# Second attention: f32 scores, 64-row context products, and transposes moved in the step

## The chip, the cores and the metric

The kernel runs on one core of one Trainium2 chip. The metric is the device time of one execution in microseconds (us). A core has five engines that matter here: TensorE (PE, matrix products and transposes through the array; its weight loads are listed as PEld), VectorE (DVE), ScalarE (ACT), GpSimd (POOL), and SyncE (SP), which issues most DMAs. Each engine runs its own program in order and waits on semaphores for the others.

## The reference, cut to what matters

The program computes two blocks on 64 sequences of 64 tokens and 256 features: attention, feed-forward, attention, mixture of experts. The change touches the second attention only (layer norm of x comes first, the result is added to x):

```python
q = (hidden_states @ Wq).reshape(B, Sq, H, D)          # H = 16 heads, D = 128
k = (encoder_hidden_states @ Wk).reshape(B, Skv, H, D)  # 64 context rows of 128
v = (encoder_hidden_states @ Wv).reshape(B, Skv, H, D)
q = rmsnorm(q, gq)
k = rmsnorm(k, gk)
scores = jnp.einsum('bqhd,bkhd->bhqk', q, k) * scale
attn = jax.nn.softmax(scores, axis=-1)
out = jnp.einsum('bhqk,bkhd->bqhd', attn, v).reshape(B, Sq, H * D)
return out @ Wo
```

All data is f32. The kernel never forms v: it weighs the raw context with the probabilities and multiplies by the product Wv Wo of each head, made once.

## The kernel before, in words

Four stages run one after another: `attention0`, `ffn0`, `attention1` (the one changed) and `experts1`. `attention1` first prepares weights, then works on T = 32 tiles of 128 tokens (two sequences each), each in 4 chunks of 4 heads: 128 chunks. The work is software-pipelined by hand. Each engine has a function `step(ch, slot)`, called once per chunk; in it stand, in a written order, that chunk's early work and late work of chunks one to five steps back (`ch.back(2)` is the chunk two steps earlier). So that order is each engine's queue.

For a chunk, in the names of the program:

- `project` (PE): keys into PSUM bank `c_b_k` (3 products; each f32 operand is split into a high and a low part, and three products of parts are summed), queries into `c_b_q` (6 products).
- `squares` (ACT), `sum_squares` (DVE), `inverse_norms` (ACT: Ln, then Exp), `normalise_heads` (DVE, into `c_qk`): the rms norm.
- `split_heads` (POOL) with `high_keys` (ACT): `c_qk` into high and low f16 parts, `c_qk_p`. `transpose_heads` (PE) transposes both parts of keys and queries, 16 transposes into `c_b_t`; `copy_heads` (ACT) brings them to `c_qkT`.
- `scores` (PE): for 4 heads and 2 sequences three f16 products, 24 in all; the two sequences write the upper and the lower 64 partitions of bank `c_b_s`. `shift_scores`, `sum_probs` (DVE), `exponent` (ACT), `divide` (POOL): softmax, into `c_pn`.
- `transpose_probs` (PE, bank `c_b_pT`), `copy_probs` (ACT).
- `weigh_context` (PE, bank `c_b_pc`): probabilities times context. A transposed tile holds two heads in its two halves of 64 partitions, so the context is kept twice in `c_ctx_z`, each time with zeros in the other half, and each product runs over all 128 partitions: 4 f32 products, each of which the trace shows as 2 passes.
- `high_contexts` (ACT), `low_contexts` (DVE): split into two parts, `c_pc`; `project_output` (PE): 12 products into `c_b_out`. `add_residual` (DVE) once per tile.
- Once per tile, in the step of chunk 2, `transpose_inputs` (PE) makes the next tile's transposed inputs, which `whole_inputs`, `high_inputs` (ACT) and `low_inputs` (POOL) pass on.

## Time and profile before

| what | value |
|---|---|
| time, median of 3 runs | 1886.65 us (1886.57 to 1887.46) |
| the profiled execution's own time | 1887.11 us |
| its span, first to last instruction | 1885.3 us |
| PE busy in the span | 1707.6 us (91%) |
| DVE, ACT, POOL busy | 1330.1, 1180.1, 941.2 us |
| mean granted TensorE clock | 0.964 |

Times in the profile are from the start of the span. PE's busy time counts a product until its result is out, and products overlap, so what a group of products costs is read from the start of the group to the start of the next. The stage that changes lies at about 770 to 1660 us.

### The profile page before, as it was taken

The page shows a single profiled execution, that of the slowest core. Times are in us where ns is not written, and L with a number is a line of the kernel's source. Part 1 is how long each engine was busy: PE and PEld are TensorE (multiplying, and loading weights), DVE is VectorE, ACT ScalarE, POOL GpSimd, SP SyncE. Part 2 cuts the span into 40 slices and gives each one's busy share as a digit, 9 for nine tenths or more (in the row PEclk, how much of TensorE's full clock was granted, in tenths as well). Part 3 has the DMA queues.
Part 4 walks back from the last instruction along what each step waited for, and adds up shares of the span by engine and source line. Part 5 has one row for each costly group of instructions (what it writes and reads, how often), then busy time and mean ns, then how long its engine had stood idle before and what let it go on. Part 6 is the DMA issues. An engine that isn't in the chain of part 4 may idle for free. (4 is left out here: it accounts for less than half of the span.)

```text
span 1885.3 us, 48984 instructions
## 1 busy us (share of the span) xinstructions
PE 1707.6 (91%) x17338; PEld 1427.5 (76%) x17338; DVE 1330.1 (71%) x3023; ACT 1180.1 (63%) x2175; POOL 941.2 (50%) x887
## 2 busy tenths in 40 slices
PE   4888888876999999589999999999999999979998
PEld 3666666664888887578888888888888888868665
DVE  5999999986444444568787787878778788766333
ACT  3777777773322232368888888888888888756222
POOL 2677777763100000156666666666666666506566
PEclk8899999987999999889999999999999999999999
DMA  5000000003200000230000000000000000013442
GB/s 164 6 6 6 6 6 6 5 2 97 87 1 0 0 0 0 84 96 9 14 14 14 12 9 14 14 14 7 14 14 14 14 7 15 7 27 129 135 124 81
DMA packets 68035, 59.89 MB, mean 32 GB/s; under 512 B 16506, under 2 KB 63998, under 8 KB 67328
## 3 DMA queue, kind: packets, MB, share of 16 engines
q1 hardware_dynamic: 62688, 46.39, 8.5%
q0 software_dynamic: 5280, 12.61, 2.0%
q8 instruction: 41, 0.67, 0.2%
q14 instruction: 26, 0.21, 0.0%
HBM read 42.16 MB, written 18.65 MB: 32 GB/s over the span
## 5 line engine op out<-in xcount | busy, mean ns | idle before, releaser
L1443 POOL TENSOR_TENSOR c_qk_p<-c_qk,c_zero 128x512 f16<-128x512 f32 x128 | 133.3, 1041 | 268.9 <-PE c_b_t L1215 149.0
L1310 ACT COPY c_qkT<-c_b_t 128x1024 f16<-128x1024 f16 x256 | 255.6, 999 | 0.0
L1364 DVE TENSOR_REDUCE c_ssq<-c_sq 128x4 f32<-128x512 f32 x256 | 173.6, 684 | 84.2 <-ACT c_sq L1293 80.7
L1253 PEld LDWEIGHTS c_b_out<-c_wm,c_pc 128*128 128x128 f32 x1536 | 198.3, 188 | 19.6 <-DVE c_pc L1393 5.8
L1253 PE MATMUL c_b_out<-c_wm,c_pc 128*128 128x256 f32 x1536 | 204.3, 282 | 5.1 <-DVE c_pc L1393 3.3
L1202 PE MATMUL c_b_q<-c_wq,c_xT 128*128 128x512 f32 x768 | 202.9, 400 | 0.0
L1371 DVE SCALAR_TENSOR_TENSOR c_qk<-c_b_k,c_inv,c_gain 128x128 f32<-128x128 f32 x512 | 144.2, 344 | 83.1 <-ACT c_inv L1300 83.1
L1202 PEld LDWEIGHTS c_b_q<-c_wq,c_xT 128*128 128x128 f32 x768 | 147.0, 191 | 35.5
L841 ACT ACTIVATE b_sg<-b_gate 128x512 f32<-128x512 f32 x64 | 38.3, 599 | 191.8 <-PE b_gate L779 191.7
L1244 PE MATMUL c_b_pc<-c_probT,c_ctx_z 128*128 128x128 f32 x1024 | 147.3, 287 | 9.2 <-issue 5.1
L1445 POOL TENSOR_TENSOR c_qk_p<-c_qk,c_qk_p 128x512 f16<-128x512 f32 x128 | 151.1, 1181 | 0.0
L1447 POOL TENSOR_TENSOR c_qk_p<-c_qk,c_qk_p 128x512 f16<-128x512 f32 x128 | 149.8, 1170 | 0.0
L1089 POOL MEMSET c_ctx_z<- 128x1024 uint32 x1 | 1.0, 952 | 294.2 <-POOLq L656 294.2
L616 POOL TENSOR_TENSOR a_probT<-a_probT_f,a_probT 128x1024 f16<-128x1024 f32 x64 | 136.7, 2136 | 12.6 <-ACT a_probT L396 12.6
L1305 ACT CAST c_qk_p<-c_qk 128x512 f16<-128x512 f32 x128 | 79.2, 619 | 99.1 <-DVE c_qk L1371 99.0
L1244 PEld LDWEIGHTS c_b_pc<-c_probT,c_ctx_z 128*128 128x128 f32 x1024 | 123.9, 191 | 20.5 <-issue 8.1
L1215 PE MATMUL c_b_t<-c_id,c_qk_p 128*128 128x128 f16 x2048 | 136.1, 220 | 0.0
L1197 PE MATMUL c_b_k<-c_wk,c_xT 128*128 128x512 f32 x384 | 122.8, 428 | 8.8 <-DVE c_qk L1373 6.6
L1215 PEld LDWEIGHTS c_b_t<-c_id,c_qk_p 128*128 128x128 f16 x2048 | 125.9, 98 | 1.9 <-POOL c_qk_p L1447 0.4
L921 DVE TENSOR_TENSOR b_hid<-b_up,b_sg 128x512 f32<-128x512 f32 x64 | 44.2, 691 | 90.3 <-PE b_up L779 79.6
L604 POOL TENSOR_TENSOR a_rot<-a_rot_c,a_rot_s 128x512 f32<-128x512 f32 x32 | 40.6, 1269 | 119.8 <-DVE a_rot_s L502 119.7
L392 ACT COPY a_probT_f<-b_pT 128x1024 f32<-128x1024 f32 x64 | 64.6, 1009 | 53.2 <-PE b_pT L279 53.2
(295 smaller groups left out, 4519.5 us busy)
## 6 DMA issues: line engine op xcount, KB each, us to landing
expert_rows_in<-blank_row SPq DMA_DIRECT2D x39, 128.5 KB, 2.8
d_ring<-expert_rows_in SPq DMA_DIRECT2D x39, 128.5 KB, 2.2
x_sb<-in_x SPq DMA_DIRECT2D x4, 1024.0 KB, 8.7
c_ctx_z<-in_ctx SPq DMA_DIRECT2D x64, 64.0 KB, 2.3
token_base<-x_sb SPq DMA_DIRECT2D x8, 512.0 KB, 3.0
a_ctx<-in_ctx SPq DMA_DIRECT2D x32, 64.0 KB, 1.8
next_weights<-in_L_xattn_Wo SPq DMA_DIRECT2D x1, 2048.0 KB, 8.2
next_weights<-in_L_xattn_Wq SPq DMA_DIRECT2D x1, 2048.0 KB, 11.4
```

The source lines that it names most:

```text
L616: pool.tensor_tensor(probT[:, h, 1, :, :].rearrange("p i n -> p (i n)"), probT_f[:, h, :], probT[:, h, 0, :, :].rearrange("p i n -> p (i n)"),
L1197: mm = pe.matmul(b_k[:, :], xT[a][:, KD * P:KD * P + P], wk[b][:, cols], start=(m == 0), stop=(m == 2))
L1202: mm = pe.matmul(b_q[:, :], xT[a][:, k * P:(k + 1) * P], wq[b][:, k, cols], start=(m == 0), stop=(m == 3 * KD - 1))
L1215: mm = pe.transpose(b_t[i][:, at:at + P // 2].bitcast(F16), qk_p[:, ch.c % 2, i, part, h * HD1:(h + 1) * HD1], id16[:, :])
L1244: mm = pe.matmul(out, ctx_z[:, slot, hp, b, :], probT[:, :, b * SEQ:(b + 1) * SEQ], start=True, stop=True)
L1253: mm = pe.matmul(b_out[:, 0:D], pc[a][:, h, :], wm[b][:, ch.c * CH + h, :], start=(ch.c == 0 and h == 0 and m == 0), stop=(ch.c == CHUNKS ...
L1310: act.copy(qkT[:, i, :, :, :].rearrange("p a h n -> p (a h n)"), b_t[i][:, :].bitcast(F16)).then_inc(s["t_used"], 1)
L1364: dve.tensor_reduce(ssq[:, i * CH:(i + 1) * CH], sq[:, i, :].rearrange("p (h d) -> p h d", d=HD1), AX.X, ALU.add).then_inc(s["ssq_done"], 1)
L1371: last = dve.scalar_tensor_tensor(out=qk[:, 1, at], in0=b_k[:, at], scalar=inv[:, CH + h:CH + h + 1], in1=gain[:, :], op0=ALU.mult, op1=AL ...
L1443: pool.tensor_tensor(high[:, 0], qk[:, 0, :], zero[:, :].broadcast_to([P, CH * HD1]), ALU.add).then_inc(s["q_high"], 1)
L1445: pool.tensor_tensor(low[:, 1], qk[:, 1, :], high[:, 1], ALU.subtract).then_inc(s["part_split"], 1)
L1447: pool.tensor_tensor(low[:, 0], qk[:, 0, :], high[:, 0], ALU.subtract).then_inc(s["part_split"], 1)
```

## The change

Five things change in `attention1`; nothing else does.

1. Scores in f32: `split_heads` and `high_keys` go, `c_qk` is transposed directly (8 f32 transposes in place of 16 f16), and each score is one f32 product (8 in place of 24). The gain of the norms moves from DVE into the ACT copy of the transposed keys (`copy_keys`). The norm of the keys is now one DVE instruction in place of four, and sums, Ln, Exp and norms signal for keys and queries apart.
2. Context products over 64 rows: `c_ctx_k` has no zeros; the products of the two halves read the two halves of the partitions and write two PSUM banks, `pc_heads[0]` and `pc_heads[1]`. The transposed probabilities `b_pT` now lie in the first of these banks, so `transpose_probs` has a new wait, for the low split of the chunk before (`pc_split`).
3. The order in each engine's step. `transpose_heads` runs in the chunk's own step, near its end, `transpose_probs` last; scores come one step later, no longer two.
4. `c_pc` has two buffers.
5. In the preparation a POOL memset, a DVE cast of the identity and SP's wait for the memset go; the gains are loaded as one number per partition.

```diff
-        gain = sb("c_gain", [P, HD1])
+        gain = sb("c_gain", [P, 2])
...
-        ctx_z = sb("c_ctx_z", [P, 2, 2, 2, CD])
+        ctx_k = sb("c_ctx_k", [P, 2, 2, CD])
...
-        qk_p = sb("c_qk_p", [P, 2, 2, 2, CH * HD1], F16)
-        qkT = sb("c_qkT", [P, 2, 2, CH, P], F16)
-        zero = sb("c_zero", [P, 1])
+        qkT = sb("c_qkT", [P, 2, CH, P])
...
-        pc = [sb(f"c_pc{i}", [P, CH, P], F32R) for i in range(2)]
-        b_q, b_k, b_s, b_pT, b_pc, b_out = (ps("c_b_" + n) for n in ("q", "k", "s", "pT", "pc", "out"))
+        pc = [sb(f"c_pc{i}", [P, 2, CH, P], F32R) for i in range(2)]
+        b_q, b_k, b_s, b_out = (ps("c_b_" + n) for n in ("q", "k", "s", "out"))
         b_t = [ps(f"c_b_t{i}") for i in range(2)]
-        names = ("zero_set", "xT_whole", "xT_high", "xT_split", "qk_done", "sq_done", "ssq_done", "lns_done", "inv_done",
-                 "norm_done", "k_high", "q_high", "part_split", "t_done", "t_used", "s_done", "max_done", "sub_done", "exp_done",
+        b_pc = ps("c_b_pc", (P, 2 * BANK))
+
+        half = CH // 2 * P
+        b_pT = b_pc[:, half:2 * half]
+        pc_heads = [b_pc[:, 0:half], b_pc[:, 3 * half:4 * half]]
+        pc_both = b_pc[:, :].rearrange("p (g r) -> p g r", g=4)[:, 0:4:3, :].rearrange("p e (i n) -> p e i n", i=CH // 2)
+
+        def both_heads_of_pair(tile):
+            return tile.rearrange("p (i e) n -> p e i n", e=2)
...
-                have(pe, s["norm_done"], 2 * ch.n)
+                have(pe, s["norm_done"], 2 * ch.n - 1)
...
+                have(pe, s["norm_done"], 2 * ch.n)
...
-                if ch.c == 1 and before(ch.t, T - 1):
-                    have(pe, s["xT_whole"], ch.t + 2)
                 for i in (1, 0):
-                    have(pe, s["part_split"], 2 * ch.n + 2 - i)
+                    have(pe, s["norm_done"], 2 * ch.n + 2 - i)
                     have(pe, s["t_used"], 2 * ch.n - i)
-                    for part in range(2):
-                        for h in range(CH):
-                            at = (part * CH + h) * (P // 2)
-                            mm = pe.transpose(b_t[i][:, at:at + P // 2].bitcast(F16), qk_p[:, ch.c % 2, i, part, h * HD1:(h + 1) * HD1], id16[:, :])
+                    if i == 0 and ch.c == CHUNKS - 2 and before(ch.t, T - 1):
+                        have(pe, s["xT_whole"], ch.t + 2)
+                    for h in range(CH):
+                        mm = pe.transpose(b_t[i][:, h * P:(h + 1) * P], qk[:, i, h * HD1:(h + 1) * HD1], ident[:, :])
...
-                        for m, (x, y) in enumerate(SPLITS):
-                            mm = pe.matmul(b_s[seq, h * SEQ:(h + 1) * SEQ], qkT[:, 0, x, h, seq], qkT[:, 1, y, h, seq], start=(m == 0), stop=(m == 2))
+                        mm = pe.matmul(b_s[seq, h * SEQ:(h + 1) * SEQ], qkT[:, 0, h, seq], qkT[:, 1, h, seq], start=True, stop=True)
...
+                have(pe, s["pc_split"], ch.n)
...
-                for hp in range(2):
-                    for b in range(2):
-                        out = b_pc[:, :].rearrange("p (i e b q) -> p i e b q", i=CH // 2, e=2, b=2)[:, :, hp, b, :]
-                        mm = pe.matmul(out, ctx_z[:, slot, hp, b, :], probT[:, :, b * SEQ:(b + 1) * SEQ], start=True, stop=True)
+                for b in range(2):
+                    for hp in range(2):
+                        rows, seq = slice(hp * SEQ, (hp + 1) * SEQ), slice(b * SEQ, (b + 1) * SEQ)
+                        out = pc_heads[hp].rearrange("p (i b q) -> p i b q", i=CH // 2, b=2)[:, :, b, :]
+                        mm = pe.matmul(out, ctx_k[rows, slot, b, :], probT[rows, :, seq], start=True, stop=True)
...
-                if ch.back(2).real:
-                    transpose_heads(ch.back(2))
                 if ch.real:
                     project(ch)
+                if ch.back(1).real:
+                    scores(ch.back(1))
+                if ch.back(3).real:
+                    weigh_context(ch.back(3), slot if ch.c >= 3 else 1 - slot)
+                if ch.c == CHUNKS - 2 and before(ch.t, T - 1):
+                    transpose_inputs(ch.t + 1, 1 - slot)
                 if ch.back(4).real:
                     project_output(ch.back(4))
-                if ch.back(3).real:
-                    transpose_probs(ch.back(3))
-                if ch.c == CHUNKS - 2 and before(ch.t, T - 1):
-                    transpose_inputs(ch.t + 1, 1 - slot)
+                if ch.real:
+                    transpose_heads(ch)
                 if ch.back(2).real:
-                    scores(ch.back(2))
-                if ch.back(3).real:
-                    weigh_context(ch.back(3), slot if ch.c >= 3 else 1 - slot)
+                    transpose_probs(ch.back(2))
 
             steps(pe, step, TAIL)
...
+            def inverse_norms(ch, i):
+                heads = slice(i * CH, (i + 1) * CH)
+                have(act, s["ssq_done"], 2 * ch.n + 2 - i)
+                act.activation(lns[:, heads], ssq[:, heads], ACT.Ln, bias=eps_col[:, 0:1], scale=1.0 / HD1).then_inc(s["lns_done"], 1)
...
+            def copy_keys(ch):
+                have(act, s["t_done"], 2 * ch.n + 1)
                 have(act, s["s_done"], ch.n)
-                act.copy(qkT[:, i, :, :, :].rearrange("p a h n -> p (a h n)"), b_t[i][:, :].bitcast(F16)).then_inc(s["t_used"], 1)
+                act.activation(qkT[:, 1, :, :].rearrange("p h n -> p (h n)"), b_t[1][:, :], ACT.Copy, scale=gain[:, 0:1]).then_inc(s["t_used"], 1)
+
+            def copy_queries(ch):
+                have(act, s["t_done"], 2 * ch.n + 2)
+                act.copy(qkT[:, 0, :, :].rearrange("p h n -> p (h n)"), b_t[0][:, :]).then_inc(s["t_used"], 1)
...
+                have(act, s["m_used"], ch.n - 1)
+                act.copy(both_heads_of_pair(pc[0][:, ch.c % 2, :, :]), pc_both).then_inc(s["pc_high"], 1)
...
-                if ch.back(4).real:
-                    high_contexts(ch.back(4))
-                if ch.back(3).real:
-                    exponent(ch.back(3))
-                if ch.back(2).real:
-                    copy_heads(ch.back(2), 1)
                 if ch.real:
-                    squares(ch)
-                if ch.back(2).real:
-                    copy_heads(ch.back(2), 0)
-                if ch.real:
-                    inverse_norms(ch)
-                if ch.back(3).real:
-                    copy_probs(ch.back(3))
-                if ch.c == CHUNKS - 2 and before(ch.t, T - 1):
-                    whole_inputs(ch.t + 1)
+                    squares(ch, 1, b_k)
+                    squares(ch, 0, b_q)
+                    inverse_norms(ch, 1)
                 if ch.c == CHUNKS - 1 and before(ch.t, T - 1):
                     high_inputs(ch.t + 1)
                 if ch.real:
-                    high_keys(ch)
+                    inverse_norms(ch, 0)
+                if ch.back(3).real:
+                    high_contexts(ch.back(3))
+                if ch.c == CHUNKS - 2 and before(ch.t, T - 1):
+                    whole_inputs(ch.t + 1)
+                if ch.real:
+                    copy_keys(ch)
+                    copy_queries(ch)
+                if ch.back(1).real:
+                    exponent(ch.back(1))
+                if ch.back(2).real:
+                    copy_probs(ch.back(2))
 
             steps(act, step, TAIL)
...
+            def normalise_heads(ch, i, bank):
+                have(dve, s["inv_done"], 2 * ch.n + 2 - i)
+                have(dve, s["t_done"], 2 * ch.n - i)
+                dve.tensor_tensor(qk[:, i, :].rearrange("p (h d) -> p h d", d=HD1), bank[:, :].rearrange("p (h d) -> p h d", d=HD1),
+                                  inv[:, i * CH:(i + 1) * CH].unsqueeze(2).broadcast_to([P, CH, HD1]), ALU.mult).then_inc(s["norm_done"], 1)
...
-                if ch.back(4).real:
-                    low_contexts(ch.back(4))
+                if ch.real:
+                    sum_squares(ch, 1)
+                    sum_squares(ch, 0)
+                if ch.real:
+                    normalise_heads(ch, 1, b_k)
+                    normalise_heads(ch, 0, b_q)
                 if ch.back(3).real:
-                    sum_probs(ch.back(3))
-                if ch.back(5).real and ch.back(5).c == CHUNKS - 1:
-                    add_residual(ch.back(5).t)
-                if ch.real:
-                    sum_squares(ch)
-                    normalise_heads(ch)
-                if ch.back(2).real:
-                    shift_scores(ch.back(2))
+                    low_contexts(ch.back(3))
+                if ch.back(1).real:
+                    shift_scores(ch.back(1))
+                    sum_probs(ch.back(1))
+                if ch.back(4).real and ch.back(4).c == CHUNKS - 1:
+                    add_residual(ch.back(4).t)
                 if ch.c == 1 and before(ch.t, T - 1) and not is_first(ch.t):
...
-            def split_heads(ch):
-
-                high, low = (qk_p[:, ch.c % 2, :, part, :] for part in range(2))
-                have(pool, s["norm_done"], 2 * ch.n + 2)
-                have(pool, s["t_done"], 2 * ch.n - 2)
-                pool.tensor_tensor(high[:, 0], qk[:, 0, :], zero[:, :].broadcast_to([P, CH * HD1]), ALU.add).then_inc(s["q_high"], 1)
-                have(pool, s["k_high"], ch.n + 1)
-                pool.tensor_tensor(low[:, 1], qk[:, 1, :], high[:, 1], ALU.subtract).then_inc(s["part_split"], 1)
-                have(pool, s["q_high"], ch.n + 1)
-                pool.tensor_tensor(low[:, 0], qk[:, 0, :], high[:, 0], ALU.subtract).then_inc(s["part_split"], 1)
...
-                if ch.back(3).real:
-                    divide(ch.back(3))
                 if ch.c == CHUNKS - 1 and before(ch.t, T - 1):
                     low_inputs(ch.t + 1)
-                if ch.real:
-                    split_heads(ch)
+                if ch.back(1).real:
+                    divide(ch.back(1))
```

Program order of PE in one ordinary step (not that of chunk 2) in the steady part; one row is one group of products, `x` the count in the program. Before:

```order
L1215 MATMUL c_b_t<-c_id,c_qk_p 128x128 x16
L1197 MATMUL c_b_k<-c_wk,c_xT 128x512 x3
L1202 MATMUL c_b_q<-c_wq,c_xT 128x512 x6
L1253 MATMUL c_b_out<-c_wm,c_pc 128x256 x12
L1232 MATMUL c_b_pT<-ident_sb,c_pn 128x128 x2
L1225 MATMUL c_b_s<-c_qkT 64x64 x24
L1244 MATMUL c_b_pc<-c_probT,c_ctx_z 128x2x64 x4
```

And of the change (its own line numbers):

```order
L1200 MATMUL c_b_k<-c_wk,c_xT 128x512 x3
L1206 MATMUL c_b_q<-c_wq,c_xT 128x512 x6
L1226 MATMUL c_b_s<-c_qkT 64x64 x8
L1247 MATMUL c_b_pc<-c_probT,c_ctx_k 128x2x64 x4
L1256 MATMUL c_b_out<-c_wm,c_pc 128x256 x12
L1217 MATMUL c_b_t<-ident_sb,c_qk 128x128 x8
L1234 MATMUL c_b_pc<-ident_sb,c_pn 128x128 x2
```

The head transposes (`c_b_t`) stood first and were of the chunk two steps back; they now stand last but one and are of the chunk that is projected at the step's start. The last row is `transpose_probs`, whose bank is now part of `c_b_pc`.

Program order of DVE in an ordinary step, from the sums of squares on (`REGISTER_ALU` is loop bookkeeping). Before:

```order
L1364 TENSOR_REDUCE c_ssq<-c_sq 128x4
L31 REGISTER_ALU
L1364 TENSOR_REDUCE c_ssq<-c_sq 128x4
L31 REGISTER_ALU
L1371 SCALAR_TENSOR_TENSOR c_qk<-c_b_k,c_inv,c_gain 128x128 x4
L1373 TENSOR_TENSOR c_qk<-c_b_q,c_inv 128x512
L1379 TENSOR_REDUCE c_mx<-c_b_s 128x4
L31 REGISTER_ALU
L1382 TENSOR_TENSOR c_prob<-c_b_s,c_mx 128x256
L1393 TENSOR_TENSOR c_pc<-c_b_pc,c_pc 128x512
L1386 TENSOR_REDUCE c_den<-c_prob 128x4
L1389 RECIPROCAL c_rden<-c_den 128x4
```

And of the change:

```order
L1364 TENSOR_REDUCE c_ssq<-c_sq 128x4
L31 REGISTER_ALU
L1364 TENSOR_REDUCE c_ssq<-c_sq 128x4
L1369 TENSOR_TENSOR c_qk<-c_b_k,c_inv 128x512
L1369 TENSOR_TENSOR c_qk<-c_b_q,c_inv 128x512
L1390 TENSOR_TENSOR c_pc<-c_b_pc,c_pc 128x2x2x128
L1375 TENSOR_REDUCE c_mx<-c_b_s 128x4
L1378 TENSOR_TENSOR c_prob<-c_b_s,c_mx 128x256
L1382 TENSOR_REDUCE c_den<-c_prob 128x4
L1385 RECIPROCAL c_rden<-c_den 128x4
```

`low_contexts` (`c_pc`) moved from behind the shift of the scores to right behind the norm of the queries, and the four keys' norms became one row.

## Rows read from the trace of the kernel before

**Rows 1.** The page's slices: busy tenths of PE, and the granted clock.

```profile
PE   4888888876999999589999999999999999979998
PEclk8899999987999999889999999999999999999999
```

**Rows 2.** Busy time of the engines in a stretch of the steady part.

```profile
core 0: us, PE busy (x) PEld busy (x) DVE busy (x) ACT busy (x) POOL busy (x), PEclk, DMA share, GB/s
850.00:950.00 100.00, 99.09 (x1096) 87.18 (x1096) 80.59 (x196) 80.92 (x160) 62.46 (x65) 1.00 0.04 11
```

**Rows 3.** PE's timeline: start us, duration us, engine, line, operation, tiles, count.

```profile
1105.32 0.41 PE L1188 MATMUL c_b_t<-ident_sb,c_xln 128*128 128x128 f32 x2
1105.56 0.27 PE L1189 MATMUL c_b_t<-ident_sb,c_ctx 128*128 128x128 f32 x1
1105.76 0.57 PE L1225 MATMUL c_b_s<-c_qkT 128*64 128x64 f16 x24
1106.27 1.16 PE L1244 MATMUL c_b_pc<-c_probT,c_ctx_z 128*128 128x128 f32 x8
1107.26 1.06 PE L1215 MATMUL c_b_t<-c_id,c_qk_p 128*128 128x128 f16 x16
1108.13 0.94 PE L1197 MATMUL c_b_k<-c_wk,c_xT 128*128 128x512 f32 x3
1108.90 1.56 PE L1202 MATMUL c_b_q<-c_wq,c_xT 128*128 128x512 f32 x6
1110.31 1.59 PE L1253 MATMUL c_b_out<-c_wm,c_pc 128*128 128x256 f32 x12
1111.73 0.38 PE L1232 MATMUL c_b_pT<-ident_sb,c_pn 128*128 128x128 f32 x2
1112.06 0.58 PE L1225 MATMUL c_b_s<-c_qkT 128*64 128x64 f16 x24
```

**Rows 4.** PE's timeline: the output products of chunks 1 and 122 (counted from 0).

```profile
833.24 1.58 PE L1253 MATMUL c_b_out<-c_wm,c_pc 128*128 128x256 f32 x12
...
1631.00 1.57 PE L1253 MATMUL c_b_out<-c_wm,c_pc 128*128 128x256 f32 x12
```

**Rows 5.** Waits, 850 to 1400 us: total us, times, longest.

```profile
PEld c_b_s L1225 <- ACT c_qkT L1310: 10.6, 62, 0.2
```

**Rows 6.** PE's timeline in the first attention: two groups of f32 work.

```profile
344.85 1.07 PE L279 MATMUL b_pT<-ident_sb,a_prob 128*128 128x128 f32 x8
...
399.77 0.66 PE L240 MATMUL b_vo<-a_wv,a_xcT 128*64 128x128 f32 x8
```

**Rows 7.** ACT's timeline in the step of rows 3; in brackets idle time and releaser.

```profile
1107.46 0.59 ACT L1324 CAST c_pc<-c_b_pc 128x512 fp32r<-128x512 f32 x1
...
1110.51 0.60 ACT L1293 ACTIVATE c_sq<-c_b_q 128x512 f32<-128x512 f32 x1 [0.41 <-PE c_b_q L1202]
1111.00 1.00 ACT L1310 COPY c_qkT<-c_b_t 128x1024 f16<-128x1024 f16 x1
1111.89 0.31 ACT L1297 ACTIVATE c_lns<-c_ssq,eps_col 128x8 f32<-128x8 f32 x1
1112.23 0.21 ACT L1300 ACTIVATE c_inv<-c_lns 128x8 f32<-128x8 f32 x1
```

**Rows 8.** DVE's timeline in the same step.

```profile
1106.69 0.68 DVE L1373 TENSOR_TENSOR c_qk<-c_b_q,c_inv 128x512 f32<-128x512 f32 x1
1107.29 0.42 DVE L1379 TENSOR_REDUCE c_mx<-c_b_s 128x4 f32<-128x256 f32 x1
...
1108.16 0.68 DVE L1393 TENSOR_TENSOR c_pc<-c_b_pc,c_pc 128x512 fp32r<-128x512 f32 x1
...
1111.14 0.69 DVE L1364 TENSOR_REDUCE c_ssq<-c_sq 128x4 f32<-128x512 f32 x1 [0.32 <-ACT c_sq L1293]
1112.48 1.13 DVE L1371 SCALAR_TENSOR_TENSOR c_qk<-c_b_k,c_inv,c_gain 128x128 f32<-128x128 f32 x4 [0.66 <-ACT c_inv L1300]
```

**Rows 9.** DVE's and PE's timelines in the stage's tail, where PE waits for DVE.

```profile
1648.08 0.69 DVE L1393 TENSOR_TENSOR c_pc<-c_b_pc,c_pc 128x512 fp32r<-128x512 f32 x1 [0.83 <-ACT c_pc L1324]
...
1648.83 1.69 PE L1253 MATMUL c_b_out<-c_wm,c_pc 128*128 128x256 f32 x12 [0.51 <-DVE c_pc L1393]
```

More of the change, by code:

```diff
@@ L1078, in _ @@
                 dve.wait_ge(s["g_in"], 32)
[L1079 removed]
+                dve.tensor_tensor(gain[:, 0:1], gain[:, 0:1], gain[:, 1:2], ALU.mult).then_inc(s["g_set"], 1)
                 low_queries(0)
@@ L1302, in high_keys, with squares @@
-            def high_keys(ch):
-                have(act, s["norm_done"], 2 * ch.n + 1)
-                have(act, s["t_done"], 2 * ch.n - 3)
-                act.copy(qk_p[:, ch.c % 2, 1, 0, :], qk[:, 1, :]).then_inc(s["k_high"], 1)
-            def copy_heads(ch, i):
-                have(act, s["t_done"], 2 * ch.n + 2 - i)
+            def squares(ch, i, bank):
+                have(act, s["qk_done"], 2 * ch.n + 2 - i)
+                have(act, s["ssq_done"], 2 * ch.n - i)
+                act.activation(sq[:, i, :], bank[:, :], ACT.Square).then_inc(s["sq_done"], 1)
```

68 lines of the change are left out of this document (21 added, 47 removed).

## The prediction

> **What bounds the kernel now.** I read the page's slices first: PE is busy nine tenths or more in all the slices of the second attention but its first, and its granted clock is at the full 2.4 GHz level there throughout [rows 1]. In a stretch of 100 us in its steady part PE is busy 99, DVE 80.6, ACT 80.9 and POOL 62.5 [rows 2]. So the stage is paced by PE, and what a step costs is what PE's groups cost from start to start. For an ordinary step that is, from PE's timeline [rows 3]: head transposes 0.87 (1107.26 to 1108.13), keys 0.77, queries 1.41, output products 1.42, transposed probabilities 0.33, scores 0.51 (1105.76 to 1106.27), context products 0.99 (1106.27 to 1107.26): 6.30 us. The input transposes add 0.44 in one step of four (1105.32 to 1105.76), so 6.41 in the mean. The real pace, over 121 steps between two output groups, is (1631.00 - 833.24)/121 = 6.593 us [rows 4]. The 0.18 between are holes: the largest wait listed is that of the scores for ACT's copy of the transposed heads, 10.6 us in 62 waits [rows 5]. The stage holds 128 steps, so 0.1 us per step is 12.8 us of the kernel, and the other engines count only through loops that PE must wait for.
>
> **The change on PE.** Keys, queries, output products and transposed probabilities stay as they are: 0.77 + 1.41 + 1.42 + 0.33 = 3.93.
> Head transposes: 8 f32 in place of 16 f16. In the first attention a group of 8 f32 transposes of this shape is 1.07 wide from start to last end [rows 6], the 16 of now 1.06 [rows 3]. So 0.88 in place of 0.87.
> Scores: 8 f32 products in place of 24 f16. An f32 product shows as two passes (the context products are 4 in the code and 8 in rows 3), so 16 passes with 64 moving columns, written alternately to the two halves of the partitions. The trace has no such shape; the nearest is the value product of the first attention, f32, also in alternating halves, 8 passes of 128 columns, so the same number of columns in all: 0.66 wide [rows 6], against 0.57 for the 24 now [rows 3]. I take 0.51 + 0.09 = 0.60. From below, 0.51 (nothing lost); from above, 16 passes one behind the other at the pace of the context products (0.99/8 = 0.12), 1.98.
> Context products: still 8 passes of 128 columns, now pairs over two halves of the rows with outputs in two banks. If the halves run side by side as column halves do, the group is as wide as the value product's, 0.66 in place of 1.16: 0.99 - 0.50 = 0.49. If they don't, 0.99 stays. I take 0.49, because the value product is the same number of passes of the same width and type; only the axis that is halved differs.
> PE's step is then 3.93 + 0.88 + 0.60 + 0.49 = 5.90, and 6.34 in the step with input transposes.
> One thing speaks against this sum. Where the array goes over to column halves, the row shows a little lost time: the scores start 0.20 after the last input transpose, which follows its neighbour at 0.12 [rows 3]. The change has three such passages per step (whole to columns, columns to rows, rows to whole) where there were two, so I allow up to 0.1, which is within the wait found below.
> The Trainium skill, TensorEngine Tiling (Array Packing), section Key Properties, says that changing the tiling mode drains TensorE. The rows agree as far as the 0.08 goes; taken at its dearest, a whole transpose of 0.27 [rows 3] for the third passage, the rule would give steps of 6.17 and 6.61 and a time of about 1847 us.
>
> **The loop that the new order closes.** Transposes now stand in the step in which their heads are projected, so PE's own wait for the norms counts. From the moment PE is done with issuing the queries (1110.31 in rows 3), the rows of before give the lags: squares start +0.20 (1110.51) [rows 7], sum of squares +0.63 (1111.14) [rows 8], Ln +0.75 (1111.89), Exp +0.34 (1112.23) [rows 7], a norm +0.25 (1112.48) [rows 8]: 2.17. The keys' share of all this is hidden. Their norm fits on DVE between: sum 0.69 and norm 0.68, each 0.08 overlapped with the next (1106.69 + 0.68 against 1107.29), make 1.21 of the 1.34 from sum to norm [rows 8]. Their Ln and Exp (0.31 + 0.21) run while DVE sums the queries. Without that cover each would add its whole length. The queries' norm occupies DVE 0.60; then comes `low_contexts`, 0.68 [rows 8]. PE follows DVE by 0.06 (1648.08 + 0.69 to 1648.83) [rows 9].
> So the query transposes may start at 2.17 + 0.68 + 0.06 = 2.91. PE itself reaches them after scores, context, output and key transposes: 0.60 + 0.49 + 1.42 + 0.44 = 2.95. No wait there. They end at 3.39. But `transpose_probs`, last in the step, waits for the low split: 2.17 + 0.60 + 0.68 + 0.06 = 3.51. That is the new wait, 0.12 us; behind it in PE's queue stand the next chunk's keys and queries, and so all that follows. The loop is 3.51 + 0.33 + 0.77 + 1.41 = 6.02 us, a little over PE's own 5.90. In the step with input transposes PE's 6.34 is longer and the wait is gone.
> `high_contexts` on ACT must be out before the low split: it comes behind the queries' Exp at about 2.13 and takes 0.59 [rows 7], so it ends near 2.65, 0.12 ahead of the split's start at 2.77; a two-bank read that is slower than this would show at once.
> ACT behind it: copies of keys and queries, which end at about 4.3 (they wait for PE's transposes), exponent and copy of the probabilities to about 5.2. The next keys' squares could start at 4.8 and take 0.6, the next queries' squares at 6.2. So ACT has some 0.4 in hand; this is what would be late next.
>
> **What else moves, at no cost.** ACT's two copies of 1.00 become two of about 0.59 (same elements per partition as the split of the contexts) [rows 7], the gain rides in one of them, a cast goes, Ln and Exp come twice: less work on an engine busy 81%. DVE's four norms of the keys, 1.13 [rows 8], become one of 0.68. POOL loses three of its four operations per chunk. The second buffer of `c_pc` takes the wait for the output products off ACT; it is not waited for in the steady part now. The preparation loses a few short instructions. Fill and drain of the pipeline I leave as they are, within 5 us.
>
> **The sum.** Three steps of 6.02 and one of 6.34: 6.10 in place of 6.593, 0.493 less. 128 times that is 63 us. From the profiled execution's own 1887.1 (its span is 1885.3, the median of the runs 0.5 lower): 1824 us.
>
> **The rivals.**
> A. The row halves do not run side by side: context products stay 0.99, PE's step is 6.40, with input transposes 6.84, mean 6.51. The loop no longer shows. 0.08 x 128 = 11: about 1876. For it: no f32 row halves stand in the rows that I lean on. Against: the column halves do overlap.
> B. The loop is longer than the rows say: it has six hand-overs between engines that I took at the shortest lags seen. If each costs 0.06 more, as PE's follow-up of DVE costs in itself, the loop is 6.38 and also covers the long step: 0.21 x 128 = 27, about 1860. Against: the lags in the sum are all measured on the same pairs of engines.
> C. The clock. In the first attention, where PE is busy in eight tenths, slices show 0.8 and 0.9 of the clock [rows 1]. If PE's new waits and shorter groups bring that into this stage, a tenth of some 780 us is lost: about 1900, slower. Against: PE would be busy in about 97% of a step.
> D, on the other side: the score products do not pair. Each of the 16 passes then costs 0.12, the group 1.98, PE's step 7.28 and 7.72: mean 7.39, 0.80 x 128 = 102 more, about 1989. It decides from a group of 1.18 on, where the mean PE step reaches 6.593. For it: no row shows f32 passes of 64 columns, and 1.18 is only twice what I take. Against: the 24 f16 products of now in the same halves take 0.51, which they could not one behind the other at such a price, and the f32 value product pairs.
>
> **How the numbers follow.** The forecast has 0.65, with a range of its own from 1806 (a mean step of 5.96: PE alone at 5.85, without the loop's wait and with cheaper scores, and 0.11 for the input transposes) to 1845. B has 0.12, A 0.13, C 0.04, D 0.04, and 0.02 is left for no change at all. From 1806 to 1870 lie the forecast and most of B; with A's near edge that is 8 in 10. A measurement of this kernel can tell 0.2%, 4 us, from no change. Faster: forecast, A, B: 0.90. Slower: C and D: 0.08.
>
> **What would show it.** After: output groups 6.02 apart, 6.34 in every fourth step; the context group about 0.5 from start to next start, the score group about 0.6; PE waiting about 0.1 before `transpose_probs`, released by DVE's `c_pc`; no wait of the query transposes beyond some hundredths; the clock at 1.00 from 820 us on. A context group near 1.0 is A; waits of PE above 0.3 a step, for `c_qk` or `c_pc`, are B. The prediction is wrong if the score group is over 1 us or if ACT, not PE, is found at the end of each step.

## The result, and the profile after

The changed kernel takes 1824.17 us (median of 4 runs, 1822.66 to 1825.62) against 1886.92 us for the kernel before (4 runs on the same chip, 1886.57 to 1887.46): a ratio of 0.9668, 95% interval 0.9656 to 0.9681, 62.75 us less. The forecast was 1824. The total is met more closely than its parts: the step came out 0.08 us longer than forecast and the ends of the stage 10 to 12 us shorter.

Slices and busy time of the changed kernel, to be read against [rows 1, 2]:

```profile
PE   4788888887899999869999999999999999989998
PEclk9899999997899999989999999999999999999999
```

```profile
850.00:950.00 100.00, 100.00 (x912) 84.94 (x910) 79.28 (x157) 71.80 (x186) 14.49 (x21) 1.00 0.06 14
```

PE is now busy without a gap (100.00 of 100 us, before 99.09) at the full granted clock; ACT has gone from 80.92 to 71.80, POOL from 62.46 to 14.49. So PE paces each step even more strictly than before. One ordinary step on PE's timeline, from one key product to the next; what a group costs is its start to the next start:

```profile
1107.99 0.94 PE L1200 MATMUL c_b_k<-c_wk,c_xT 128*128 128x512 f32 x3
1108.77 1.57 PE L1206 MATMUL c_b_q<-c_wq,c_xT 128*128 128x512 f32 x6
1110.27 0.69 PE L1226 MATMUL c_b_s<-c_qkT 128*64 128x64 f32 x16
1110.88 0.72 PE L1247 MATMUL c_b_pc<-c_probT,c_ctx_k 64*128 64x128 f32 x8
1111.53 1.70 PE L1256 MATMUL c_b_out<-c_wm,c_pc 128*128 128x256 f32 x12
1113.07 1.04 PE L1217 MATMUL c_b_t<-ident_sb,c_qk 128*128 128x128 f32 x8
1113.94 0.38 PE L1234 MATMUL c_b_pc<-ident_sb,c_pn 128*128 128x128 f32 x2
1114.08 0.48 PE L1200 MATMUL c_b_k<-c_wk,c_xT 128*128 128x512 f32 x1
```

| group | before [rows 3] | forecast | measured |
|---|---|---|---|
| keys, queries | 0.77 + 1.41 | 0.77 + 1.41 | 0.78 + 1.50 |
| scores | 0.51 | 0.60 | 0.61 |
| context products | 0.99 | 0.49 | 0.65 |
| output products | 1.42 | 1.42 | 1.54 |
| head transposes | 0.87 | 0.88 | 0.87 |
| transposed probabilities | 0.33 | 0.33 | 0.14 |
| sum | 6.30 | 5.90 | 6.09 |

The pace over 121 steps is read from the output groups that answer to [rows 4]:

```profile
820.84 1.69 PE L1256 MATMUL c_b_out<-c_wm,c_pc 128*128 128x256 f32 x12
...
826.91 1.69 PE L1256 MATMUL c_b_out<-c_wm,c_pc 128*128 128x256 f32 x12
...
1574.84 1.70 PE L1256 MATMUL c_b_out<-c_wm,c_pc 128*128 128x256 f32 x12
```

(1574.84 - 826.91)/121 = 6.181 us, against 6.593 before and 6.10 forecast: 0.412 less per step, 121 x 0.412 = 50 us (128 x 0.412 = 53 where I had 63). The rest of the gain lies at the ends. The output group of chunk 1 starts at 826.91, before at 833.24: 6.3 us. From chunk 122 to the last output product the changed kernel takes 20.6 us (1574.84 to 1595.46), the kernel before 29.4 (1631.00 to 1660.38): 8.8 us. Together that is 65 us, as the spans of the two profiled executions have it (1820.8 against 1885.3); the medians of the runs differ by 62.75. The last output group before, and the last rows of the stage now:

```profile
1658.70 1.68 PE L1253 MATMUL c_b_out<-c_wm,c_pc 128*128 128x256 f32 x12 [1.40 <-DVE c_pc L1393]
```

```profile
1591.65 0.71 PE L1247 MATMUL c_b_pc<-c_probT,c_ctx_k 64*128 64x128 f32 x8 [0.46 <-ACT c_probT L1321]
1592.30 3.16 PE L1256 MATMUL c_b_out<-c_wm,c_pc 128*128 128x256 f32 x24
```

The last two chunks' output products stand in one run of 24, and nothing waits between them: in the new order a chunk's low split stands one step ahead of its output products, and two buffers allow it. Behind chunk 122 PE waits 2.0 us in all (0.60, 0.96 and 0.46 in its timeline), before 5.5 (1.75, 0.51, 1.40, 0.46 and 1.40). Both tails have five output groups behind the last keys, but the new one has one group of scores and one of head transposes less there.

The wait that I expected before `transpose_probs` is not there. PE was done with issuing the queries 0.10 before the scores' 1110.27 (a gap that the next part explains), at 1110.17. On DVE the low split follows the queries' norm:

```profile
1112.29 0.69 DVE L1369 TENSOR_TENSOR c_qk<-c_b_q,c_inv 128x512 f32<-128x512 f32 x1
1112.90 0.68 DVE L1390 TENSOR_TENSOR c_pc<-c_b_pc,c_pc 128x512 fp32r<-128x512 f32 x1
```

It ends at 1113.58, 3.41 behind the queries; the forecast had 3.45 without the hand-over. But PE came to the probability transposes only at 1113.94, 3.77 behind the queries, where I had 3.39. The loop was right; PE was later than it.

### The profile page after: what moved, and what is told of

Same layout as the page of the kernel before. It is cut to its first block and busy times, and to the rows that moved or that the text cites. A ratio compares the mean times of both kernels' runs of the same rounds, so it can differ in the third digit from the quotient of the medians.

```text
span 1820.8 us, 43782 instructions
## 1 busy us (share of the span) xinstructions
PE 1660.9 (91%) x15290; PEld 1365.5 (75%) x15290; DVE 1283.0 (70%) x2638; ACT 1065.9 (59%) x2303; POOL 522.3 (29%) x501
## 5 line engine op out<-in xcount | busy, mean ns | idle before, releaser
L1439 POOL TENSOR_TENSOR c_pn<-c_prob,c_rden 128x256 f32<-128x256 f32 x128 | 78.6, 614 | 644.6 <-DVE c_rden L1385 644.6
L1308 ACT ACTIVATE c_qkT<-c_b_t,c_gain 128x512 f32<-128x512 f32 x128 | 88.0, 688 | 107.7 <-PE c_b_t L1217 107.7
L1217 PE MATMUL c_b_t<-ident_sb,c_qk 128*128 128x128 f32 x1024 | 133.8, 273 | 5.7 <-DVE c_qk L1369 5.6
L1217 PEld LDWEIGHTS c_b_t<-ident_sb,c_qk 128*128 128x128 f32 x1024 | 114.6, 141 | 7.9 <-DVE c_qk L1369 7.9
L1295 ACT ACTIVATE c_sq<-c_b_q 128x512 f32<-128x512 f32 x128 | 76.4, 597 | 73.4 <-PE c_b_q L1206 73.4
L1300 ACT ACTIVATE c_lns<-c_ssq,eps_col 128x4 f32<-128x4 f32 x256 | 75.4, 295 | 35.6 <-DVE c_ssq L1364 32.0
L1247 PE MATMUL c_b_pc<-c_probT,c_ctx_k 64*128 64x128 f32 x1024 | 91.6, 298 | 1.4 <-ACT c_probT L1321 1.4
L1390 DVE TENSOR_TENSOR c_pc<-c_b_pc,c_pc 128x512 fp32r<-128x512 f32 x128 | 87.2, 681 | 3.7 <-ACT c_pc L1326 3.7
L1226 PE MATMUL c_b_s<-c_qkT 128*64 128x64 f32 x2048 | 87.8, 228 | 0.6 <-ACT c_qkT L1312 0.6
L1369 DVE TENSOR_TENSOR c_qk<-c_b_k,c_inv 128x512 f32<-128x512 f32 x128 | 87.8, 686 | 0.5
```

The source lines that it names most:

```text
L1217: mm = pe.transpose(b_t[i][:, h * P:(h + 1) * P], qk[:, i, h * HD1:(h + 1) * HD1], ident[:, :])
L1226: mm = pe.matmul(b_s[seq, h * SEQ:(h + 1) * SEQ], qkT[:, 0, h, seq], qkT[:, 1, h, seq], start=True, stop=True)
L1247: mm = pe.matmul(out, ctx_k[rows, slot, b, :], probT[rows, :, seq], start=True, stop=True)
L1308: act.activation(qkT[:, 1, :, :].rearrange("p h n -> p (h n)"), b_t[1][:, :], ACT.Copy, scale=gain[:, 0:1]).then_inc(s["t_used"], 1)
L1369: dve.tensor_tensor(qk[:, i, :].rearrange("p (h d) -> p h d", d=HD1), bank[:, :].rearrange("p (h d) -> p h d", d=HD1), inv[:, i * CH:(i + ...
L1390: dve.tensor_tensor(low, pc_both, high.bitcast(F32), ALU.subtract).then_inc(s["pc_split"], 1)
```

## The experiments

**What a passage costs.** The table shows where the 0.19 went: the context products, and two groups that the change does not touch (queries and output products); the transposed probabilities got 0.19 back. Of this, 0.10 is the gap ahead of the scores, which now stands in the queries; the other 0.08 comes from the keys, which now follow these transposes and start 0.03 behind the last transpose where transposes follow one another at 0.11. The context products, the queries and the output products are all neighbours of a passage between whole and halved array. Read pass by pass in the trace of the changed kernel (start to next start, in us, medians of the steps from 850 to 1500 us; the two passes of a pair count as one; usual is the spacing within the group that is left, or on the second line of a passage within the one that is entered):

```
last query pass -> first score pair     0.326   usual 0.232   +0.09
first -> second score pair              0.107   usual 0.058   +0.05
last score pair -> first context pair   0.158   usual 0.058   +0.10
first -> second context pair            0.214   usual 0.112   +0.10
last context pair -> first output pass  0.208   usual 0.112   +0.10
first -> second output pass             0.231   usual 0.118   +0.11
```

So a passage shows in two places: a gap of 0.10 ahead of the first pass of the new group, and a longer way from its first pass to its second. Together 0.14 into columns, 0.20 into rows, 0.21 back to the whole array: 0.55 per step for three passages. To measure it by itself, three runs add one small product ahead of the queries, which overwrite its result:

```diff
                 have(pe, s["norm_done"], 2 * ch.n)
+                pe.matmul(b_q[:, 0:64], ident[:, :], ident[:, 0:64], start=True, stop=True)
+                pe.matmul(b_q[0:64, 0:64], ident[:, 0:64], ident[:, 0:64], start=True, stop=True)
+                pe.matmul(b_q[:, 0:64], ident[0:64, :], ident[0:64, 0:64], start=True, stop=True)
```

One of the three lines stands in each: whole array, columns, rows. Control: 

> The changed kernel with one more f32 product per step, 128 rows by 128 columns of the array with 64 moving columns, just ahead of the query products, into the bank that these overwrite (nothing of the result changes). It stays in the whole array, so it is the control of the next two: two passes of about 0.055 us each, 0.11 per step, 14 us: about 1838 us by every theory; less if a hole takes it in.

Columns: 

> The same extra product as in the control, but on half of the columns (64) of the array, so that two passages between whole and halved array are added per step and nothing else. Theory (about 0.18 us a passage): the control's 0.11 plus 0.36, so 46 us above the control, about 1884 us. Rival, the forecast's allowance (at most 0.1 for a passage, with 0.08 as the rows of before showed it): 20 to 26 us above the control, about 1858 to 1864 us. If passages are free: as the control.

Rows, put on record after these two were measured: 

> The extra product of the earlier two runs on half of the rows (64) of the array, ahead of the query products. The control on the whole array took 1850.8 us, the one on half of the columns 1877.6. Theory (a passage costs the same whichever axis is halved, about 0.11 us): as the columns, 1874 to 1881 us. Rival (going to row halves is dearer than to column halves, 0.18 each): about 1896 us. If row halves are free to enter: about 1851 us.

Measured: control 1850.76 us (ratio to before 0.9808, 0.979 to 0.9827), columns 1877.61 (0.9952, 0.9936 to 0.9969), rows 1897.27 (1.0052, 1.0035 to 1.0069). Key group, extra product and queries in the three timelines:

```profile
1107.43 0.95 PE L1200 MATMUL c_b_k<-c_wk,c_xT 128*128 128x512 f32 x3
1108.21 0.33 PE L1203 MATMUL c_b_q<-ident_sb 128*128 128x64 f32 x2
1108.35 1.65 PE L1207 MATMUL c_b_q<-c_wq,c_xT 128*128 128x512 f32 x6
```

```profile
1102.92 0.95 PE L1200 MATMUL c_b_k<-c_wk,c_xT 128*128 128x512 f32 x3
1103.80 0.33 PE L1203 MATMUL c_b_q<-ident_sb 128*64 128x64 f32 x2
1104.05 1.66 PE L1207 MATMUL c_b_q<-c_wq,c_xT 128*128 128x512 f32 x6
```

```profile
1106.14 0.95 PE L1200 MATMUL c_b_k<-c_wk,c_xT 128*128 128x512 f32 x3
1107.02 0.43 PE L1203 MATMUL c_b_q<-ident_sb 64*128 64x64 f32 x2
1107.38 1.67 PE L1207 MATMUL c_b_q<-c_wq,c_xT 128*128 128x512 f32 x6
```

The keys last 0.78 in the control and 0.88 in the other two: the gap of 0.10 again. The extra product then takes 0.14, 0.25 and 0.36. In whole runs two passages cost 26.85 us with columns (0.21 per step, 0.105 each) and 46.51 with rows (0.36, 0.18 each). So the columns cost about what the rival had (20 to 26 us above the control; its 1858 to 1864 start from a control at 1838), the 46 us of the first theory fell, and an equal price for both fell with the rows. But the control hides a part: it cost 26.6 us and not 14, 0.21 per step, its two passes of 0.055 and 0.10 by which the wide queries behind so short a product come late. In the other two runs this lateness and the way back to the whole array lie over each other. With it two passages by way of columns are 0.21 + 0.10 = 0.31, against 0.14 + 0.21 = 0.35 from the table, and by way of rows 0.36 + 0.10 = 0.46 against 0.20 + 0.21 = 0.41. The table's prices hold within 0.05. (0.21 and 0.36 are measured; that the lateness lies inside them is read from the timelines.)

The Trainium skill, TensorEngine Tiling (Array Packing), section Key Properties, says that a change of the tiling mode drains TensorE; the gap of 0.10 at all three passages agrees. What PE's weight loads (PEld) do there shows where the time goes. The first rows are from the run with full rows, described next, in which context and output products both use the whole array; the others are from the changed kernel, with the passage from rows back to the whole array between the two groups:

```profile
1105.17 0.28 PE L1249 MATMUL c_b_pc<-c_probT,c_ctx_z 128*128 128x128 f32 x1
1105.17 0.30 PEld L1258 LDWEIGHTS c_b_out<-c_wm,c_pc 128*128 128x128 f32 x2
1105.20 0.36 PE L1258 MATMUL c_b_out<-c_wm,c_pc 128*128 128x256 f32 x1
```

```profile
1111.32 0.28 PE L1247 MATMUL c_b_pc<-c_probT,c_ctx_k 64*128 64x128 f32 x2
1111.53 0.19 PEld L1256 LDWEIGHTS c_b_out<-c_wm,c_pc 128*128 128x128 f32 x1
1111.53 0.39 PE L1256 MATMUL c_b_out<-c_wm,c_pc 128*128 128x256 f32 x1
```

Without a passage the next group's first load starts with the last pass of the old group. Across a passage it starts only with its own first pass, 0.20 later. So it is at all three passages of the changed kernel: the load starts 0.325, 0.150 and 0.200 behind the start of the last pass (medians), and between its groups on the whole array within 0.02. The price is weights that are not loaded ahead across a passage. TensorE: Matmul & The Clock Gate, section LDWEIGHTS (loading the stationary operand), of the Trainium skill gives a load of weights as columns/1.2 ns, an estimate of 0.053 us for 64 columns and 0.107 for 128. The trace lists the loads longer, at 0.137 for the scores (64 columns) and 0.187 and 0.188 for context and output products (128), as far apart as the estimates are. The part behind the first pass goes with them: 0.05, 0.10 and 0.11. The columns alone do not set it: the loads of the input transposes, 128 columns too, are listed at 0.140, and these pay 0.06 (0.165 in place of 0.109) where they follow the context products in every fourth step.

**The parts undone.** Full rows again:

```diff
-                        mm = pe.matmul(out, ctx_k[rows, slot, b, :], probT[rows, :, seq], start=True, stop=True)
+                        mm = pe.matmul(out, ctx_z[:, slot, hp, b, :], probT[:, :, seq], start=True, stop=True)
```

> The changed kernel with its context products put back to 128 rows with half of them zeros (the result is the same); the two banks, the two buffers and the order stay. Theory (a change between whole and halved array costs about 0.18 us each time; the trace of after shows 0.10 us before and 0.10 us behind the first pass): the context group goes from 0.645 to about 0.99, the output group from 1.52 back to about 1.42, so +0.25 us per step, 128 x 0.25 = 32 us: about 1856 us. Rival 1, the size of the forecast (the row halves save 0.50 per step and the passage is nearly free): +0.50 per step, about 1888 us. Rival 2 (PE is not what ends the steps any more): about 1824 us.

Measured: 1853.16 us (0.9825, 0.9806 to 0.9844), 29.0 above the changed kernel, 0.23 per step. The theory holds in its sum: the row halves save half of their 8 passes by pairing and pay for one more passage. It does not hold in its parts: the context products take 0.91 here and not 0.99, the output products 1.51 and not 1.42, because the first output pass starts 0.03 behind the last context pass and the second another 0.20 later. From the last context pass to the second output pass it is 0.23, the usual two spacings (0.112 + 0.118), against 0.44 in the changed kernel: 0.21 for the way back to the whole array, once more.

The order of the halves:

```diff
-                for b in range(2):
-                    for hp in range(2):
+                for hp in range(2):
+                    for b in range(2):
```

> The changed kernel with the two loops of the context products exchanged: both products of the upper 64 rows first, then both of the lower 64, in place of alternating halves. Theory (only neighbours in PE's queue run side by side): the four passes of a half stand one behind the other at about 0.105 us, only the middle ones pair; the context group grows by up to 0.44 and the run to at most 1824 + 56 = 1880 us; with the middle neighbours paired some 0.3 per step, about 1862 us. Rival (PE looks ahead over more than one product and pairs halves in any order): 1824 us.

Measured: 1824.05 us (0.9667, 0.9649 to 0.9685). The theory falls: in either order the 8 passes start as four pairs, 0.11 apart. In the extra product on rows the two passes of one product start 0.16 apart, so a pair is hardly that; this speaks for the rival, but which passes form a pair the trace does not name.

One buffer:

```diff
-                have(act, s["m_used"], ch.n - 1)
+                have(act, s["m_used"], ch.n)
```

(and `c_pc` with one slot). 

> The changed kernel with one buffer for the context halves in place of two. Theory: ACT's high half must then wait for the output products of the chunk before (they end 1.5 us behind the context products), the low half on DVE follows, and transpose_probs, last in PE's step, waits for it: output group done, +0.06 and 0.57 on ACT, 0.68 on DVE, against 0.88 of head transposes, so about 0.5 to 0.6 us of waiting per step, 128 x 0.55 = 70 us: about 1895 us, the gain gone. Rival (the prediction's wording, that the second buffer is not waited for in the steady part): 1824 us.

Measured: 1947.73 us (1.0321, 1.0304 to 1.0339), 123.6 above the changed kernel, 0.97 per step: more than all that the change gains. Waits from 850 to 1400 us, and PE's rows of one step:

```profile
ACT c_pc L1326 <- PE c_b_out L1256: 87.4, 78, 1.6
DVE c_pc L1390 <- ACT c_pc L1326: 79.1, 78, 1.5
PE c_b_pc L1234 <- DVE c_pc L1390: 38.6, 58, 0.7
```

```profile
1107.53 1.03 PE L1217 MATMUL c_b_t<-ident_sb,c_qk 128*128 128x128 f32 x8
1109.24 0.41 PE L1234 MATMUL c_b_pc<-ident_sb,c_pn 128*128 128x128 f32 x2 [0.68 <-DVE c_pc L1390]
```

The chain is the expected one (output products, high half, low half, `transpose_probs`), the price was not: from the end of the output products to the transposes it is 1.71 us where the expectation's terms make 1.31, since ACT starts 0.26 behind the output products in place of 0.06, and PE's 0.14 behind DVE was left out. 0.83 of the 1.71 is beyond the transposes' 0.88. In the step with input transposes PE waits ahead of the head transposes instead, for ACT's copy of the input transposes (15.7 us in 19 steps).

Probability transposes early:

```diff
+                if ch.back(3).real:
+                    transpose_probs(ch.back(3))
                 if ch.back(1).real:
                     scores(ch.back(1))
...
-                if ch.back(2).real:
-                    transpose_probs(ch.back(2))
```

(and ACT's `copy_probs` likewise). 

> The changed kernel with the probability transposes put back ahead of the scores and context products of the same chunk, and ACT's copy of them behind the squares of the queries. Theory (the copy is then between two neighbouring groups of PE): squares of the queries start 0.25 behind the queries and take 0.60, the copy 0.40, the hand-over to PE 0.15, so the probabilities are there 1.4 us behind the queries, and PE gets to the context products after 0.17 + 0.62 = 0.79: 0.6 us of waiting per step, some 77 us, about 1900 us. Rival (the place in the step is free, since the loop is not what ends it): 1824 us.

Measured: 1845.72 us (0.9782, 0.9766 to 0.9799), 21.6 above the changed kernel. The place matters, at a third of my price. PE and ACT there:

```profile
1110.08 0.38 PE L1234 MATMUL c_b_pc<-ident_sb,c_pn 128*128 128x128 f32 x2
1110.39 0.69 PE L1226 MATMUL c_b_s<-c_qkT 128*64 128x64 f32 x16
1111.19 0.71 PE L1247 MATMUL c_b_pc<-c_probT,c_ctx_k 64*128 64x128 f32 x8
```

```profile
1110.77 0.37 ACT L1321 COPY c_probT<-c_b_pc 128x256 f32<-128x256 f32 x1
```

The copy ends at 1111.14, 1.06 behind the queries and not 1.4, so the scores last 0.80 in place of 0.61.

**The parts done alone, on the kernel before.** Row halves alone ("matmul" lines as in the changed kernel, `b_pT` in the context bank):

> The kernel before with the 64-row context products alone (two banks, probability transposes beside them); scores, order and single buffers as before. Theory (the second part of the change is worth what undoing it cost, 29 us, because one more passage eats half of the saved passes): about 1858 us. Rival, the forecast's size (0.50 per step): about 1823 us. If it needs the new order to be worth anything: 1887 us.

f32 scores alone (24 f16 products, 16 f16 transposes and all splits out):

> The kernel before with f32 scores alone: f32 transposes, 8 score products in f32 instead of 24 in f16, the copies and splits into f16 halves gone; order, context products and buffers as before. Theory (PE paces, and PE's groups hardly change): head transposes +0.01, scores +0.06 to +0.10, less what PE waited for the copies of the heads (of 0.18 us of holes per step): between -0.1 and +0.1 per step, 1874 to 1900 us, about 1887. Rival (the halves on ACT, DVE and POOL were the price, and taking them off is what made the changed kernel fast): clearly faster, under 1860 us.

Both, in the old order with one buffer:

> The kernel before with both the f32 scores and the 64-row context products, but in the old order of the step and with one buffer for the context halves. Each edit alone took 19 and 21 us off. Theory 1 (the row halves alone lost some of their worth to a new wait of the probability transposes for POOL's division, because POOL was still splitting heads; with the splits gone the full 29 us come out): about 1837 us, and no wait for c_pn. Theory 2 (they simply add): about 1847 us. Theory 3 (the order and the second buffer are worth nothing in the end): 1824 us, as the changed kernel.

Measured: 1868.07 us (0.9896, 0.988 to 0.9913), 1866.01 (0.9889, 0.9872 to 0.9905) and 1831.97 (0.9717, 0.9697 to 0.9737): 19, 21 and 54.6 us off. The first two came out on neither side's number: the row halves 10 us dearer than the theory, the scores 21 us better. The scores' run has a pace of 6.456 us ((1610.74 - 829.58)/121), 0.137 less per step, though its score products are dearer: with the splits gone the holes close, and PE's listed waits from 850 to 1400 us are one of 0.3 us. The third is nearest to theory 1, and its mechanism shows. In the run with the row halves alone PE waits for POOL's division, which stands behind POOL's splits of the heads:

```profile
PEld c_b_pc L1241 <- POOL c_pn L1462: 18.6, 53, 0.5
PE c_b_pc L1241 <- POOL c_pn L1462: 7.6, 39, 0.3
```

With the splits gone, PE's waits in the same stretch come down to one row of 0.3 us, and the row halves are worth more than alone: 1866.01 - 1831.97 = 34 us. The pace of the third run is 6.188 us per step ((1577.29 - 828.50)/121, from the output groups of the same chunks), the changed kernel's 6.181. So the new order and the second buffer together give nothing per step. They give the 7.8 us at the ends: from chunk 122 on the third run needs 27.2 us, with PE waiting 0.39, 1.41 and 1.41 us for the low half between its last output groups, where the changed kernel needs 20.6.

**Fewer passages.** If passages are what is left, they can be shared. Two chunks' scores and context products in every second step:

```diff
+                if ch.c % 2 == 0:
+                    for back in (2, 1):
+                        if ch.back(back).real:
+                            scores(ch.back(back))
+                    for back in (5, 4):
+                        if ch.back(back).real:
+                            weigh_context(ch.back(back), (slot - (ch.c - back) // CHUNKS) % 2)
```

> The changed kernel with scores and context products of two chunks one behind the other in every second step, so that PE goes over to column halves, to row halves and back once in two steps; for that the scores come one and the context products one or two steps later, the head transposes between the next keys and queries, probability transposes into the keys' transposing bank, and the pipeline has two more steps at its end. Theory (a passage to or from columns costs 0.105 us, to or from rows 0.18, as the extra products measured): 0.105 + 0.18 + 0.18 = 0.47 per two steps, 0.23 per step, 30 us; the two more steps at the end give back about 4: about 1798 us. Rival 1 (the loop through the norms, or ACT, ends the steps as soon as PE is shorter): 1824 us or more. Rival 2 (the passages overlap with other waits): 1815 to 1828 us.

Measured: 2159.33 us (1.1439, 1.142 to 1.1458). Rival 1, far worse than I had thought:

```profile
850.00:950.00 100.00, 77.20 (x594) 63.65 (x595) 54.86 (x111) 51.31 (x129) 10.34 (x15) 0.89 0.04 11
```

```profile
PE c_b_t L1226 <- ACT c_probT L1335: 104.8, 63, 2.3
```

```profile
1108.19 0.42 ACT L1330 ACTIVATE c_prob<-c_prob 128x256 f32<-128x256 f32 x1 [1.67 <-DVE c_prob L1396]
1108.51 0.58 ACT L1309 ACTIVATE c_sq<-c_b_k 128x512 f32<-128x512 f32 x1
1108.99 0.36 ACT L1335 COPY c_probT<-c_b_t 128x256 f32<-128x256 f32 x1
```

```profile
1109.50 1.06 PE L1226 MATMUL c_b_t<-ident_sb,c_qk 128*128 128x128 f32 x8 [2.16 <-ACT c_probT L1335]
```

The two groups together did become shorter (1.08 + 1.09 for two chunks, 1111.89 to 1114.06, against 2 x 1.26). But the probabilities' copy stood on ACT behind the exponent, which waits for DVE, and the next keys' squares; PE's next transposes waited for the copy, and no engine was busy more than 77%. With PE idle a fifth of the time the mean granted clock of the stretch is 0.89, so part of it ran at the 1.2 GHz level: what rival C of the prediction feared, here behind real waits of PE.

Rows first:

```diff
-                if ch.back(1).real:
-                    scores(ch.back(1))
                 if ch.back(3).real:
                     weigh_context(ch.back(3), slot if ch.c >= 3 else 1 - slot)
+                if ch.back(1).real:
+                    scores(ch.back(1))
```

> The changed kernel with the context products ahead of the scores in PE's step, so that the passages go whole, rows, columns, whole instead of whole, columns, rows, whole; nothing else. Theory (a passage is paid once by the group entered, between its first two passes, 0.05 us for columns and 0.105 for rows, and once by the gap in front of the next group, 0.07 to 0.10 behind columns, 0.10 to 0.12 behind rows, as the extra products showed; the dearest one is from columns straight to rows): entering rows from the whole array and the whole array from columns saves up to 0.09 us per step, 0 to 11 us: 1813 to 1824 us, about 1818. Rival 1 (the price belongs to the pair of groups and not to the order): 1824 us. Rival 2 (the probabilities' copy, now needed 0.6 us earlier, is late): above 1824 us, with a wait of the context products for ACT's copy in the trace.

Measured: 1825.26 us (5 runs, 0.9675, 0.9661 to 0.9688). No gain. The trace shows the same six prices in the other order (0.327 and 0.213 into rows, 0.208 and 0.107 into columns, 0.158 and 0.231 back to the whole array): each belongs to the group that is entered, and so the sum does not depend on the order.

## Why the prediction was right, and where it was not

- **PE bounds, and the sum is made on PE.** Right: the measured step is PE's sum, 6.09 and 6.34 with input transposes, and the largest waits listed for other engines cost nothing. That 6.34 was forecast too is luck: the input transposes add 0.25 and not 0.44, which held the gap ahead of the scores a second time (an ordinary step has it in the transposed probabilities).
- **Head transposes 0.88, scores 0.60.** Right (0.87, 0.61). Rival D is out: the f32 score products pair, and a pair starts every 0.058 us.
- **Context products 0.49.** The step that failed, in size: 0.65. The pairing is as forecast (four pairs 0.112 apart; rival A is out), but 0.49 was taken from a group that I read without its neighbours. The group is 0.72 wide and not 0.66, as rows cost 0.05 more to enter than the columns of the value product, and behind it 0.10 of gap stands ahead of the output products, where the kernel before went on within the whole array.
- **"I allow up to 0.1" for three passages.** The same miss from the other side. The 0.08 in the rows of before was one of two places at which a passage shows; three now cost 0.55. The old two were already inside [rows 3], some 0.3 in all (0.10 of gap in the transposed probabilities, 0.02 and 0.10 in the scores, 0.10 in the context products), so the passages add 0.25. The net miss per step is 0.19: 0.16 in the context products, 0.09 in the queries, 0.12 in the output products, less 0.19 in the probabilities.
- **The loop of 6.02 with a wait of 0.12 before `transpose_probs`.** The loop's times are right (low split at 3.41 against 3.45), the wait did not come because PE is longer. Rival B, which would make the hand-overs longer, is out. ACT's reserve was there: it waited 49.1 us for the queries over 89 steps.
- **"It is not waited for in the steady part now."** True of the kernel before, and misleading: in the new order the high half stands in the step of its own context products, and there the second buffer carries 124 us.
- **Fill and drain within 5 us.** Wrong by a factor: 6.3 us up to the second output group and 8.8 us in the tail, about 12 more than 128 steps of 0.412 explain in the profiled executions. The tail was there to be counted: 3.5 us of its waits, and two groups less.
- **The total.** A step 0.08 us too short (10 us) and ends 10 to 12 us too long nearly cancel. The mechanism held; that 1824 was met to the microsecond is partly luck.

What stays open is why the loads of the transposes are listed at 0.140 us and those of the output products at 0.188, both on 128 columns, and with them what the way back to the whole array costs; no run varied the load of the entered group by itself.

## What to carry to other kernels

Products on halves of the array pair as hoped, but read their price with both neighbours: count the passages between whole, columns and rows in one step of the loop, and charge each about 0.10 us of gap and, behind the first pass, up to one more spacing of the group that is entered. A group of eight short passes can lose half of what it wins. An edit that looks idle (a second buffer) may be the condition of another (the new order): undo each alone before calling it free. And count the groups and waits in the tail.

## What was not expected of the hardware

- A passage costs 0.14 us into columns, 0.20 into rows and 0.21 back to the output products, is paid by the group that is entered, and in either order. In whole runs, there and back: at least 0.21 by way of columns and 0.36 by way of rows. At a passage the first weight load of the new group starts 0.15 to 0.33 behind the last pass of the old one; within the whole array within 0.02 of it (medians).
- The order in which the two row halves are issued did not matter (1824.05 against 1824.17 us).
- One product of two 0.055 us passes in front of six wide ones costs 0.21 us: 0.11 of its own, and 0.10 by which the wide ones behind it come late.
